# Mixture of experts on one core: the eight experts written out, a tree of branches on TensorE around two of three layers, and the third layer in token blocks

**Trace summary.** One profiled execution on the slowest core, in us unless ns is written; L12 is line 12 of the kernel. 1 busy time (PEld: TensorE's weight loads), 2 busy tenths in 40 slices (PEclk: granted clock), 3 DMA queues, 4 the chain that ended last, 5 costly groups with the idle time before them and its releaser, 6 DMA issues.

```text
span 1475.4 us, 19444 instructions
## 1 busy us (share of the span) xinstructions
PE 1281.9 (87%) x6060; PEld 1056.9 (72%) x6061; DVE 710.8 (48%) x1280; ACT 649.2 (44%) x1246; POOL 377.5 (26%) x356
## 2 busy tenths in 40 slices
PE   1698999999899989759989979879669999796994
PEld 1566876787587758638878869669469788695883
DVE  4777647756774776454324424333224433342441
ACT  2566556646665665224334333333234433332441
POOL 2655345426543644210110011101101110111011
PEclk9699999999999999759999989989879999898997
DMA  6120011002000000532442434434414533344242
GB/s 163 43 58 1 1 52 50 0 1 75 25 0 27 25 0 0 185 125 72 128 104 94 136 76 129 111 66 133 116 46 143 131 114 115 74 130 117 73 123 36
DMA packets 47373, 114.33 MB, mean 77 GB/s; under 512 B 6063, under 2 KB 15953, under 8 KB 47169
## 3 DMA queue, kind: packets, MB, share of 16 engines
q1 hardware_dynamic: 39681, 94.23, 20.5%
q0 software_dynamic: 7488, 17.83, 6.5%
HBM read 97.88 MB, written 14.16 MB: 76 GB/s over the span
## 4 chain that ended last, share of the span: by engine, by line
PE 49%; issue 7%; DVE 1%; POOL 1%; DMA 1%; ACTq 0%; ACT 0%; SPq 0%; DVEq 0%; POOLq 0%
PE bank_h L32 12%; PE bank_h L33 11%; PE bank_h L34 11%; PE bank_y L34 4%; PE bank_y L33 4%; PE bank_y L32 4%; PE bank_t L1181 2%; PE bank_t L1191 1%; PE bank_t L1151 1%; PE bank_h L1158 0%; POOL out_x L908 0%; DMA iota<-in_iota 0%; DMA xg<-xn_rows,idx_next 0%; PE bank_t L1198 0%; POOL xg L899 0%
## 5 line engine op out<-in xcount | busy, mean ns | idle before, releaser
L1122 DVE TENSOR_TENSOR h_lo<-h_full,h_hi 128x448 fp32r<-128x448 f32 (+3 forms) x128 | 82.2, 642 | 422.6 <-ACT h_hi L962 422.5
L961 ACT ACTIVATE h_full<-bank_h 128x448 f32<-128x448 f32 (+3 forms) x128 | 71.6, 559 | 308.1 <-PE bank_h L34 308.0
L32 PE MATMUL bank_h<-h_hi,w_hi 128*128 128x448 f32 (+3 forms) x512 | 193.2, 377 | 0.0
L33 PE MATMUL bank_h<-h_lo,w_hi 128*128 128x448 f32 (+3 forms) x512 | 190.5, 372 | 0.0
L34 PE MATMUL bank_h<-h_hi,w_lo 128*128 128x448 f32 (+3 forms) x512 | 190.4, 372 | 0.0
L1047 DVE TENSOR_TENSOR w_lo<-raw,w_hi 128x1024 fp32r<-128x1024 f32 x128 | 156.1, 1225 | 33.4 <-ACT w_hi L935 33.4
L32 PE MATMUL bank_h<-xT_hi,w_hi 128*128 128x448 f32 (+3 forms) x256 | 106.4, 416 | 70.3 <-issue 70.3
L899 POOL DMA_INDIRECT xg<-xn_rows,idx_next x36 | 38.4, 1065 | 417.4 <-DVE idx_next L1071 409.1
L935 ACT ACTIVATE w_hi<-raw 128x1024 fp32r<-128x1024 f32 x132 | 139.3, 1061 | 0.0
L250 POOL TENSOR_TENSOR turned<-turned,sin_q 128x448 f32<-128x448 f32 x96 | 120.1, 1267 | 71.2 <-ACT turned L331 71.2
L257 POOL TENSOR_TENSOR probs<-probs,rinv 112x375 f32<-112x375 f32 x128 | 103.5, 811 | 133.0 <-DVE rinv L439 133.0
(11 more groups left out here) (211 smaller groups left out, 2693.8 us busy)
## 6 DMA issues: line engine op xcount, KB each, us to landing
raw<-in_units SPq DMA_DIRECT2D x132, 512.0 KB, 3.5
wq_raw<-in_wq SPq DMA_DIRECT2D x16, 256.0 KB, 2.7
wo<-in_wo SPq DMA_DIRECT2D x16, 256.0 KB, 2.7
wc_raw<-in_wc SPq DMA_DIRECT2D x16, 192.0 KB, 2.7
acc<-in_x SPq DMA_DIRECT2D x4, 448.0 KB, 6.0
out_x<-acc SPq DMA_DIRECT2D x1, 1792.0 KB, 12.4
xn_rows<-xn SPq DMA_DIRECT2D x1, 1792.0 KB, 15.7
wqr<-in_wqr SPq DMA_DIRECT2D x16, 96.0 KB, 2.9
```

The source lines that it names most:

```text
L32: mm(out, lhs_hi, rhs_hi, start=first, stop=False)
L33: mm(out, lhs_hi, rhs_lo, start=False, stop=False)
L961: nc.scalar.activation(h_full[:, m % 2, 0:width], bank_h[m % 3][:, 0:width], ACT.Silu)
L1122: v.tensor_tensor(h_lo[m // FK][:, m % FK, 0:width], h_full[:, m % 2, 0:width], h_hi[m // FK][:, m % FK, 0:width].bitcast(F32), ALU.subtra ...
```

**Starting point.**

| | before |
|---|---|
| median of three runs | 1476.38 us (1473.71 to 1477.04) |
| span of the profiled execution | 1475.4 us |
| TensorE matmul busy | 1281.9 us (87%) |
| weight load of TensorE | 1056.9 us (72%) |
| VectorE, ScalarE, GpSimd busy | 710.8, 649.2, 377.5 us |
| DMA, mean over the span | 77 GB/s |

**Reference program.**

```python
router_probs = softmax(x @ router_w)                       # 8 experts
top_k_probs, top_k_idx = top_k(router_probs, 4)            # 4 experts for each token
top_k_probs = top_k_probs / sum(top_k_probs)
gates[token, expert] = top_k_probs                         # else 0
h1 = silu(einsum('th,ehi->eti', x, w1))                    # 512 -> 1024
h2 = silu(einsum('eti,eij->etj', h1, w2))                  # 1024 -> 1024
out_e = einsum('etj,ejh->eth', h2, w3)                     # 1024 -> 512
out = einsum('eth,te->th', out_e, gates)
y = x + tanh(g_ffn) * out
```

**Patch.** The first eight items are written out one after the other on every engine; a loop is left for overflow items alone. ScalarE and VectorE work at the full 512 columns in both hidden layers and no longer branch. TensorE branches on the width in a binary tree, around layers 1 and 2 only; layer 3 is common code behind it, with all four blocks of 128 tokens for every width, and goes block by block instead of unit by unit. Each block's end lets ScalarE apply its gates and GpSimd scatter it. The banks of the hidden layers are cleared once ahead of the experts; the semaphore `unit_used` goes, and units 4 to 7 of the next expert wait for the whole third layer. The number of the next width is read ahead of layer 3. VectorE's items change as ScalarE's do.

```diff
-        def by_width(eng, w, layers):
-            no = eng.value_load(width_no[0:1, bass.ds(w, 1)], min_val=0, max_val=len(WIDTHS) - 1)
-            def choose(at):
-                if at == 0:
-                    layers(WIDTHS[0])
-                    return
-                with eng.If(no > at - 1):
-                    layers(WIDTHS[at])
-                with eng.Else():
-                    choose(at - 1)
-            choose(len(WIDTHS) - 1)
+        def by_width(eng, no, layers, lo=0, hi=len(WIDTHS) - 1):
+            if lo == hi:
+                layers(WIDTHS[lo])
+                return
+            middle = (lo + hi + 1) // 2
+            with eng.If(no > middle - 1):
+                by_width(eng, no, layers, middle, hi)
+            with eng.Else():
+                by_width(eng, no, layers, lo, middle - 1)
...
         def _(pool):
...
-            with pool.Fori(0, items) as w:
+            def item(w):
                 gather(w + 1)
-                pool.wait_ge(y_ready, BLK * w + BLK)
-                pool.sem_inc(scatter_begins, 1)
                 for i in range(BLK):
+                    pool.wait_ge(y_ready, BLK * w + i + 1)
+                    pool.sem_inc(scatter_begins, 1)
                     pool.indirect_dma_start(sum_rows, bass.IndirectOffsetOnAxis(ap=idx[:, i:i + 1], axis=0), y_sb[:, i, :], None,
                                             compute_op=ALU.add).then_inc(scattered, 16)
...
         def _(act):
...
+            def item(w):
+                for m in range(2 * FK):
...
+                    nc.scalar.activation(h_full[:, m % 2, :], bank_h[m % 3][:, :], ACT.Silu)
+                    nc.scalar.activation(h_hi[m // FK][:, m % FK, :], bank_h[m % 3][:, :], ACT.Silu).then_inc(h_hi_ready, 1)
...
+            for w in range(E):
+                item(w)
             items = items_count(act)
-            with act.Fori(0, items) as w:
+            with act.Fori(E, items) as w:
+                item(w)
...
+            def out_layer(w):
+                for i in range(BLK):
+                    tok = slice(i * P, (i + 1) * P)
+                    for k in range(FK):
+                        u = 12 + k // 2
+                        if i == 0:
+                            if k % 2 == 0:
+                                pe.wait_ge(unit_lo, NU * w + u + 1)
+                            pe.wait_ge(h_ready, 2 * FK * w + FK + k + 1)
+                        at = slice((k % 2) * D, (k % 2 + 1) * D)
+                        last = three_pass(mm, bank_y[i][:, :], h_hi[1][:, k, tok], h_lo[1][:, k, tok], w_hi[:, u % RING, at], w_lo[:, u % RING, at],
+                                          k == 0, k == FK - 1)
+                    last.then_inc(y_done, 1)
+                    if i < len(TURN_W):
+                        turn(w + 1, len(TURN_H) + i)
+
+            pe.wait_ge(tables_ready, 2)
+            no = width_of(pe, 0)
+            for w in range(E):
+                pe.wait_ge(xT_ready, BLK * w + BLK)
+                by_width(pe, no, lambda width: hidden_layers(w, width))
+                no = width_of(pe, w + 1)
+                out_layer(w)
             items = items_count(pe)
-            with pe.Fori(0, items) as w:
+            with pe.Fori(E, items) as w:
                 pe.wait_ge(xT_ready, BLK * w + BLK)
...
+                by_width(pe, width_of(pe, w), lambda width: hidden_layers(w, width))
+                out_layer(w)
```

More of the change, by code:

```diff
@@ L792, in build_experts @@
         unit_lo = sem("unit_lo")
-        unit_used = sem("unit_used")
         hot_ready = sem("hot_ready")
@@ L814, in build_experts, with turn_bank @@
         y_free = sem("y_free")
-        def turn_bank(n, i):
-            return bank_y[i] if isinstance(n, int) else bank_t
+        def turn_bank(first, i):
+            return bank_y[i] if first else bank_t
         block = ctx.enter_context(nc.Block())
@@ L834, in items_count, with width_of @@
             return eng.value_load(n_items[0:1, 0:1], min_val=E, max_val=NI)
-        def by_width(eng, w, layers):
-            no = eng.value_load(width_no[0:1, bass.ds(w, 1)], min_val=0, max_val=len(WIDTHS) - 1)
-            def choose(at):
-                if at == 0:
-                    layers(WIDTHS[0])
-                    return
-                with eng.If(no > at - 1):
-                    layers(WIDTHS[at])
-                with eng.Else():
-                    choose(at - 1)
-            choose(len(WIDTHS) - 1)
+        def width_of(eng, w):
+            return eng.value_load(width_no[0:1, bass.ds(w, 1)], min_val=0, max_val=len(WIDTHS) - 1)
+        def by_width(eng, no, layers, lo=0, hi=len(WIDTHS) - 1):
[7 more added lines that the diff above has]
+                by_width(eng, no, layers, lo, middle - 1)
         @block.sync
@@ L867, in _, with item, expert_of @@
             sp.dma_start(xn_rows[0:B * S, :].rearrange("(b s) d -> s b d", s=S), xn2[:]).then_inc(rows_stored, 16)
[L868 to L871, removed]
+            def item(w, e, following):
+                for u in range(NU):
                     sp.wait_ge(unit_lo, NU * w + u + 1)
                     sp.sem_inc(load_begins, 1)
[L874 to L879, removed]
+                    if u < NU - AHEAD:
+                        load(e, u + AHEAD)
+                    else:
+                        load(following, u + AHEAD - NU)
+            def expert_of(w):
+                return sp.value_load(experts[0:1, bass.ds(w, 1)], min_val=0, max_val=E - 1)
+            for w in range(E - 1):
+                item(w, w, w + 1)
+            items = items_count(sp)
+            item(E - 1, E - 1, expert_of(E))
+            with sp.Fori(E, items) as w:
+                item(w, expert_of(w), expert_of(w + 1))
             sp.wait_ge(rows_stored, 64)
@@ L901, in _ @@
             gather(0)
-            items = items_count(pool)
-            with pool.Fori(0, items) as w:
+            def item(w):
                 gather(w + 1)
-                pool.wait_ge(y_ready, BLK * w + BLK)
-                pool.sem_inc(scatter_begins, 1)
                 for i in range(BLK):
+                    pool.wait_ge(y_ready, BLK * w + i + 1)
+                    pool.sem_inc(scatter_begins, 1)
                     pool.indirect_dma_start(sum_rows, bass.IndirectOffsetOnAxis(ap=idx[:, i:i + 1], axis=0), y_sb[:, i, :], None,
@@ L911, in _ @@
                 pool.sem_inc(y_free, 1)
+            for w in range(E):
+                item(w)
+            items = items_count(pool)
+            with pool.Fori(E, items) as w:
+                item(w)
         @block.scalar
@@ L925, in unit @@
                 act.wait_ge(raw_loaded[u % RAW], 16 * ((NU // RAW) * w + u // RAW + 1))
-                if AHEAD <= u < RING - 1:
-                    act.wait_ge(unit_used, (AHEAD - 1) * w + u - AHEAD + 1)
-                elif u == RING - 1:
+                if AHEAD <= u < RING:
                     act.wait_ge(y_done, BLK * w + BLK)
@@ L935, in unit, with turned @@
                 nc.scalar.activation(w_hi[:, u % RING, :], raw[:, u % RAW, :], ACT.Copy).then_inc(unit_hi, 1)
-            def turned(n, i):
+            def turned(n, i, first=False):
                 act.wait_ge(xT_done, BLK * n + i + 1)
-                nc.scalar.activation(xT_hi[:, :, i * P:(i + 1) * P], turn_bank(n, i)[:, :].rearrange("p (k s) -> p k s", k=DK), ACT.Copy).then_inc(xT_hi_ready, 1)
+                nc.scalar.activation(xT_hi[:, :, i * P:(i + 1) * P], turn_bank(first, i)[:, :].rearrange("p (k s) -> p k s", k=DK), ACT.Copy).then_inc(xT_hi_ready, 1)
             for b in range(B):
@@ L951, in _ @@
             for i in range(BLK):
-                turned(0, i)
-            items = items_count(act)
-            with act.Fori(0, items) as w:
[L955 to L981, removed]
@@ new lines, in _ @@
+                turned(0, i, True)
+            def item(w):
+                for m in range(2 * FK):
+                    n = 2 * FK * w + m
+                    act.wait_ge(h_done, n + 1)
+                    if m >= 2:
+                        act.wait_ge(h_ready, n - 1)
+                    nc.scalar.activation(h_full[:, m % 2, :], bank_h[m % 3][:, :], ACT.Silu)
+                    nc.scalar.activation(h_hi[m // FK][:, m % FK, :], bank_h[m % 3][:, :], ACT.Silu).then_inc(h_hi_ready, 1)
+                    if m >= FK or m % 2:
+                        unit(w, AHEAD + unit_of(m))
+                    if m in TURN_H:
+                        turned(w + 1, TURN_H.index(m))
+                for u in range(NU - 4, NU):
+                    unit(w, AHEAD + u)
+                    if u in TURN_W:
+                        turned(w + 1, len(TURN_H) + TURN_W.index(u))
+                act.wait_ge(cur_ready, w + 1)
+                for i in range(BLK):
+                    act.wait_ge(y_done, BLK * w + i + 1 + BLK)
+                    if i == 0:
+                        act.wait_ge(y_free, w + 1)
```

(118 more changed lines are left out.)

**Estimate beforehand.** TensorE was taken to bound the expert stage, losing time at expert borders: 57 us of jumps replace 79 us of waits, saving 22 us, while the fourth block and shorter end cancel. Forecast 1455 us, range 1420 to 1492 us.

**Outcome.** New time over old: 1.030, so slower.

The changed kernel took 1521.63 us (1516.31 to 1523.31, four runs) against 1476.71 us for the kernel before: 1.030 times as long, with an interval of 1.0284 to 1.0311. It is slower by 45 us.

What follows compares the result with a forecast made beforehand.

Steps and rivals of the forecast that it cites:

- a gain of 22 us: Borders between experts on TensorE: 57 us of paid jumps in place of 79 us of waits, 22 us saved.
- the fourth block of the narrow expert: Layer 3 of the expert of width 384: 24 more matmuls at 0.23 us, 5.6 us more.
- The sum of the jumps: Into and out of TensorE's tree: 7 jumps in, 7 to 13 out; likeliest 11 paid at 5.17 us, 57 us.
- 79 us of waits: TensorE from 680 us on, kernel before: 67.9 us before experts' first matmuls plus 11.5 us for DVE, 79.4 us together.
- 5.17 us: Price of one Else jump: two more jumps into width 384 than into 448 cost 10.34 us.
- The slower ending: Every jump out of the tree a chain paid in full: 20 jumps, 103 us, about 1500 us; chance of slower 0.23.
- the 11.5 us: Two TensorE waits for DVE, where ScalarE's own branches were late; they go as ScalarE and VectorE no longer branch.
- The tail behind ScalarE's last block: Kernel's end: three of the four scatters behind the last matmul now run earlier, some 5.6 us less.

**Why the prediction was wrong.**

**The main cause: an empty ninth item.** The prediction gave 1455 us and a gain of 22 us; the kernel took 1521.63 us, 45 us more than before. It took the loop that is left behind the eight written-out experts for one that runs only where there are overflow items, and gave it no term in its sum. That is the step that failed. The body of this loop runs at least once, so with eight items in all, from 8 to 8, a whole ninth item goes through loads, three layers and scatters with no tokens in it. In the trace it fills 1420.56 to 1508.37 us, 87.8 us, and TensorE's matmuls of the whole program go from 6060 to 6516, where with eight items they are 6084: 432 for the empty one. With the loop put behind a branch, and nothing else changed, the kernel took 1434.95 us, 86.7 us less. With the loop's end raised from 8 to 9 it took 1523.01 us (one run) with the same count of matmuls: one round either way. The kernel before never met this, since its loop went from 0 to at least 8.

**The rest of the change gains more than was forecast.** The kernel with that loop behind a branch, the guarded kernel from here on, is 44 us faster than the kernel before (0.9691, interval 0.9663 to 0.9720), against the 22 us predicted. Between the two traces it is 40.8 us, and three terms make up 41.3: TensorE waits 43.0 us less, its busy time in the expert stage rises by 7.6 us, from 718.5 to 726.1 us, of which the fourth block of the narrow expert is 5.6 us, and the tail is 5.9 us shorter. Writing out the items, ScalarE and VectorE at full width and the third layer by blocks were not tried one at a time; with a row of branches in place of the tree the kernel gained 12.9 us in all.

**The sum of the jumps was mis-sized.** The prediction put 11 jumps at 5.17 us, 57 us, in place of 79 us of waits. Measured, TensorE waits 36.4 us in the guarded kernel: 10.5 us ahead of the experts and 26.0 us in the seven jumps out of the tree, 3.3 to 3.9 us each; the expert of width 384, whose body lies last, right ahead of layer 3, has no wait there. An Else jump is a jump past a body written for another width. Its price was about right, the count was not (one paid on the way in and seven on the way out, where eleven were counted), and a jump out of the tree costs less than the 5.17 us that it was given. With a row of branches in place of the tree the kernel took 1466.44 us, 31.5 us more; there one Else jump waited 0.61 us, two 5.9 to 6.9 us and four 16.4 us, so the first is free and each further one costs about 5.5 us. The tree has seven experts with none or one, and one with two, which waits 6.45 us. That 5.17 us came so close is in part luck: it is the difference of two borders of the kernel before, 26.30 us into width 384 and 15.96 us into 448, and the other two borders into 448 in the same trace wait 10.58 and 1.47 us (7.84 us for VectorE follow on the second).

**The slower ending did not come about.** The prediction had the kernel slower, at 1500 us, if 20 jumps were paid in full, with chains of up to three out of nested branches. No chain is paid: a 512-wide body sits three branches deep and its jump out waits 3.3 to 3.6 us, a 448-wide one sits two deep and waits 3.8 to 3.9 us. The kernel was slower for another reason.

**What a border costs is more than its wait.** With the widths written into the code and no branch left, the kernel took 1379.98 us, 55.0 us less than the guarded kernel, though the waits sum to only 36.4 us. The other 19.3 us are TensorE's busy time in the expert stage, 726.1 us at a granted clock of 0.97 against 706.8 us at 1.00 for the same matmuls: right after a wait of 3.3 to 3.9 us ahead of layer 3 its matmuls start every 0.43 us (the 1.2 GHz level) and soon every 0.23 us (2.4 GHz). The prediction left this out on both sides, and that cost it little: for the kernel before, the same reckoning gives an estimate of 17.3 us (718.5 us busy and 5.6 us for the block that it lacks, less 706.8 us). The page "TensorE: Matmul & The Clock Gate" of the Trainium skill, in its part on the clock gate, has exactly these two levels and lets an idle engine fall to the lower one; the trace agrees, with 0.43 and 0.23 us a matmul.

**Right.** ScalarE and VectorE at full width and without branches cost nothing: the 11.5 us in which TensorE had waited for them are gone, and no wait on them is left with the branches out. The tail behind ScalarE's last block went from 19.0 to 12.9 us, 6.1 us where 5.6 were forecast. The fourth block of the narrow expert is there (256 layer-3 matmuls of each kind instead of 248, 24 in all, 5.6 us at 0.23 us).

**What to carry to other kernels.**

When the first rounds of a loop with a counted end are written out, ask what the remaining loop does when it has nothing left: here it ran one full empty round, and a branch around it turned 3% slower into 3% faster. Compare the counts of the page's groups before and after ahead of any time; 128 to 144 tells nine rounds from eight at once. A data-dependent branch around long code costs its wait and then the slow clock behind it, together 55 us for eight experts here.

**What the runs showed of the hardware.**

The price of a jump goes with the blocks of code that have to be fetched. These are the instruction queues in two borders of the kernel before, the one of 26.30 us into width 384 and the one of 1.26 us into width 512 (packets, MB, share of 16 engines):

```profile
q8 instruction: 9, 0.15, 3.8%
q14 instruction: 11, 0.09, 1.4%
```

```profile
q8 instruction: 1, 0.02, 4.3%
q14 instruction: 2, 0.02, 4.1%
```

Over the eight experts q8 took 28 packets with no branch among them, 55 with the tree and 65 with a row of branches, and q14 took 13 each time. Only TensorE's code differs between these three kernels, so q8 carries it. Of the borders into width 384 the 7.42 us ahead of the empty item of the changed kernel hold three, the 16.36 us with a row of branches six, and the 6.45 us with the tree two. That is 2.5 to 3.2 us a packet, and up to 3.4 us for the borders into 448 with a row of branches, of two packets each. The packets are not the whole price: six of the seven jumps out of the tree show two packets as well and take 3.3 to 3.9 us, under 2 us a packet (the seventh shows one). The cheap borders show none: the four waits of 0.75 to 1.36 us ahead of experts of width 448 and 480 in the tree hold no packet on q8. The page "Runtime: NRT & Kernel Launch" of the Trainium skill, in Instruction fetch mechanics, says that a taken branch to code outside what has been fetched stalls until the target block has come; the trace agrees, with those packets in the borders that wait and none in the cheap ones. How far ahead TensorE fetches was not measured, and so why the first Else jump is free stays open.

A wait's named releaser can be a bystander. With the loop behind a branch, five of the seven waits ahead of layer 3 were put down to VectorE's low part of a weight unit (18.1 us). In the one of 3.80 us that low part ends at 1017.38 us and TensorE goes on at 1018.29 us, and it is that of an expert's sixteenth unit, while the first matmul of layer 3 asks only for the thirteenth. With the jumps gone all seven were gone.
